# A graph layer on one Trainium2 core: scaling by single columns of scalars, all sums of squares on one engine, and batch statistics read from PSUM

## What was changed

- `scale` (GpSimd): one multiply of 128x512 by a broadcast of 4 columns of scalars becomes 4 multiplies of 128x128, each by one scalar per partition.
- Sums of squares: in each turn ScalarE squared the first 128 columns and VectorE the other 3 pieces; now VectorE does all 4.
- Last block's statistics: VectorE reads them from the PSUM banks, without bias, and adds the bias to the means. The 11 blocks before are merged ahead of that into one equivalent entry. ScalarE's copy of these banks into `hT` comes later: the first half after its statistics, the second behind the root.
- First turn: relus go in pieces of 128 and 384 columns, and TensorE starts on the first piece.
- TensorE's filler matmuls: 11 instead of 18, and they no longer wait for ScalarE's copy.

```diff
@@ -30,6 +30,7 @@
 T = 32
 YS = 4
 LAG_INV, LAG_ROOT = 2, 2
+FIRST_RELU = [(0, P), (P, NPB)]
 PEELED = 3
 FIRST = 4
 BATCHES = [(0, 4), (4, 8), (8, 12), (12, 16), (16, 17)]
...
@@ -144,7 +145,8 @@
         cnt1 = sb("cnt1", [P, Q + 1])
         inv = sb("inv", [P, Q + 1])
         hT = sb("hT", [P, 2, N])
-        stats = sb("stats", [P, 2, NB + 1, 6])
+        stats = sb("stats", [P, 2, NB + 2, 6])
+        mv0 = sb("mv0", [P, 2, 2])
         row0 = sb("row0", [1, NG, SLOTS], i32)
         dcols = sb("dcols", [P, NG, SLOTS], i32)
         dloc = sb("dloc", [P, NG, SLOTS])
...
@@ -444,12 +447,14 @@
             def scale(t, buf, b, n, q0, q):
 
                 pool.wait_ge(s_yrs, t + 1)
-                rs = yrs[buf][0:n, 0:q].unsqueeze(2).broadcast_to([n, q, DX])
-                pool.tensor_tensor(xc[0:n, ds(b * Q + q0, q), :], y[buf][0:n, 0:q, :], rs, ALU.mult).then_inc(s_yo, 1)
-
-
-            last_stage(pool, scale, NB - 1)
-            scale(*turn(NB, NB % YS))
+                for k in range(q):
+                    ins = pool.tensor_scalar(xc[0:n, b * Q + q0 + k, :],
+                                             y[buf][0:n, k, :], yrs[buf][0:n, k:k + 1], None, ALU.mult)
+                ins.then_inc(s_yo, 1)
+
+
+            for t in [*range(NB - 1), NB]:
+                scale(*turn(t, t % YS))
 
 
         @block.scalar
...
@@ -536,29 +541,29 @@
             act.activation(meanT[:, :], ps_ft[0:FP, :], ACT.Identity).then_inc(s_mTs, 1)
             for j in range(2):
                 hidden_out(2 * d + j + 1, j, seg[j][:, 0:LAST_N], slice(NB * NPB, N))
-            for j, bank in enumerate((seg[3], ps_h[0])):
-                hidden_out(2 * d + j + 3, j, bank[:, :], slice(d * NPB, NB * NPB))
-
+            act.wait_ge(s_st, 2 * NB + 1)
+            hidden_out(2 * d + 3, 0, seg[3][:, :], slice(d * NPB, NB * NPB))
 
             act.wait_ge(s_mv, 2)
             act.activation(sd[:, :], mv[:, :, 1], ACT.Sqrt, bias=eps[:, 0:1]).then_inc(s_sd, 1)
+            hidden_out(2 * d + 4, 1, ps_h[0][:, :], slice(d * NPB, NB * NPB))
 
             def relu_and_root(t, buf, b, n, q0, q):
 
                 act.wait_ge(s_y, t + 1)
 
-                for j in range(1 if isinstance(t, int) and t == 0 else 2):
+                if isinstance(t, int) and t == 0:
+                    for a, z in FIRST_RELU:
+                        act.activation(rT[0][:, 0, a:z], hT[:, 0, a:z], ACT.Relu, bias=bn_t[:, 0:1],
+                                       scale=bn_s[:, 0:1]).then_inc(s_r, 1)
+                    return
+                for j in range(2):
                     act.activation(rT[buf][:, j, 0:n * q], hT[:, j, ds(b * NPB + q0 * P, n * q)], ACT.Relu,
                                    bias=bn_t[:, j:j + 1], scale=bn_s[:, j:j + 1]).then_inc(s_r, 1)
                 lagging(t, buf, LAG_ROOT, root)
 
             def root(t, buf, b, n, q0, q):
 
-                if q > 1:
-                    act.wait_ge(s_ys, t + 1 + YS)
-                    act.activation(y_sq[buf][:, 0, :], y[buf][:, 0, :], ACT.Square,
-                                   accum_out=ssq[buf][:, 0:1]).then_inc(s_sq0, 1)
-                    act.wait_ge(s_sq0, t + 1 if not isinstance(t, int) or t < NB else t)
                 act.wait_ge(s_sq, t + 1)
                 act.activation(ysd[buf][0:n, 0:q], ssq[buf][0:n, 0:q], ACT.Sqrt, bias=eps[0:n, 0:1],
                                scale=1.0 / DX).then_inc(s_ysd, 1)
...
@@ -573,6 +578,7 @@
 
 
             act.wait_ge(s_bn, 5)
+            act.wait_ge(s_hs, 2 * NB + 4)
             last_stage(act, relu_and_root)
             root(*turn(TURNS - 2, (TURNS - 2) % YS))
             scale_last(*turn(NB - 1, (NB - 1) % YS))
...
@@ -697,11 +703,14 @@
 
             def second(t, buf, b, n, q0, q):
 
-                pe.wait_ge(s_r, 2 * t + 1)
-                if isinstance(t, int) and t == 0:
-                    pe.wait_ge(s_r0, 1)
+                first = isinstance(t, int) and t == 0
+                if not first:
+                    pe.wait_ge(s_r, 2 * t + 2)
                 pe.wait_ge(s_ys, t + 1)
                 for k in range(q):
+                    if first and k < len(FIRST_RELU):
+                        pe.wait_ge(s_r, k + 1)
+                        pe.wait_ge(s_r0, k + 1)
                     for j in range(2):
                         ins = pe.matmul(seg[buf][0:n, k * DX:(k + 1) * DX], rT[buf][:, j, k * n:(k + 1) * n],
                                         w2c[:, j, :], start=j == 0, stop=j == 1)
...
@@ -741,8 +750,7 @@
                 hidden_e(d, 0, seg[3])
                 hidden_e(d, 1, ps_h[0])
 
-                pe.wait_ge(s_hs, 2 * d + 5)
-                warm_up(18, ps_ft)
+                warm_up(11, ps_ft)
 
                 pe.wait_ge(s_w2, 2)
                 last_stage(pe, second)
...
@@ -1051,20 +1059,33 @@
             dve.wait_ge(s_mTl, 1)
             dve.tensor_copy(meanT_last[:, :], seg[2][0:FP, 0:LAST_N]).then_inc(s_mTls, 1)
             block_statistics(d - 1, 1)
+
+            dve.wait_ge(s_st, 2 * d)
+            for j in range(2):
+                dve.bn_aggr(mv0[:, j, :], stats[:, j, 0:d, :].rearrange("p b k -> p (b k)")).then_inc(s_mv0, 1)
+            dve.wait_ge(s_mv0, 2)
+            whole = stats[:, :, NB + 1, :].rearrange("p j (h k) -> p j h k", k=3)
+            dve.tensor_copy(whole[:, :, :, 1], mv0[:, :, 0:1].broadcast_to([P, 2, 2])).then_inc(s_whole, 1)
+            dve.tensor_scalar(whole[:, :, :, 2], mv0[:, :, 1:2].broadcast_to([P, 2, 2]), d * NPB / 2, None,
+                              ALU.mult).then_inc(s_whole, 1)
+            dve.memset(whole[:, :, :, 0], d * NPB / 2).then_inc(s_whole, 1)
             for j in range(2):
                 statistics(2 * d + j + 1, j, slice(NB * NPB, N), slice(NB, NB + 1))
 
             dve.memset(spare[:, 4:5], 0.0).then_inc(s_y, YS)
             dve.memset(spare[:, 5:6], 0.0).then_inc(s_ys, YS)
             dve.memset(spare[:, 6:7], 0.0).then_inc(s_yo, YS)
-            statistics(2 * d + 3, 0, slice(d * NPB, NB * NPB), slice(d, NB))
-
-
-            dve.wait_ge(s_st, 2 * NB + 1)
-            dve.bn_aggr(mv[:, 0, :], stats[:, 0, :, :].rearrange("p b k -> p (b k)")).then_inc(s_mv, 1)
-            statistics(2 * d + 4, 1, slice(d * NPB, NB * NPB), slice(d, NB))
+            for j, bank in enumerate((seg[3], ps_h[0])):
+                dve.wait_ge(s_h, 2 * d + 3 + j)
+                dve.bn_stats(stats[:, j, d, :], bank[:, :]).then_inc(s_st, 1)
+
             dve.wait_ge(s_st, 2 * NB + 2)
-            dve.bn_aggr(mv[:, 1, :], stats[:, 1, :, :].rearrange("p b k -> p (b k)")).then_inc(s_mv, 1)
+            means_of = stats[:, :, d, :].rearrange("p j (h k) -> p j h k", k=3)[:, :, :, 1]
+            dve.tensor_tensor(means_of, means_of, hb[:, :].unsqueeze(2).broadcast_to([P, 2, 2]),
+                              ALU.add).then_inc(s_whole, 1)
+            dve.wait_ge(s_whole, 4)
+            for j in range(2):
+                dve.bn_aggr(mv[:, j, :], stats[:, j, d:NB + 2, :].rearrange("p b k -> p (b k)")).then_inc(s_mv, 1)
             dve.wait_ge(s_mv, 2)
             dve.tensor_scalar(bn_nm[:, :], mv[:, :, 0], -1.0, None, ALU.mult).then_inc(s_bn, 1)
             dve.wait_ge(s_sd, 1)
...
@@ -1077,10 +1098,11 @@
                                          ALU.mult, ALU.add).then_inc(s_bn, 1)
 
             dve.wait_ge(s_bn, 5)
-            dve.tensor_scalar(bn_h[:, :], hT[:, 1, 0:NPB], bn_s[:, 1:2], bn_t[:, 1:2], ALU.mult,
-                              ALU.add).then_inc(s_bn, 1)
-            dve.wait_ge(s_bn, 6)
-            dve.tensor_scalar(rT[0][:, 1, :], bn_h[:, :], 0.0, None, ALU.max).then_inc(s_r0, 1)
+            for k, (a, z) in enumerate(FIRST_RELU):
+                dve.tensor_scalar(bn_h[:, a:z], hT[:, 1, a:z], bn_s[:, 1:2], bn_t[:, 1:2], ALU.mult,
+                                  ALU.add).then_inc(s_bn, 1)
+                dve.wait_ge(s_bn, 6 + k)
+                dve.tensor_scalar(rT[0][:, 1, a:z], bn_h[:, a:z], 0.0, None, ALU.max).then_inc(s_r0, 1)
 
             def finish(t, buf, b, n, q0, q):
...
@@ -1090,7 +1112,7 @@
                 dve.tensor_tensor(y[buf][0:n, 0:q, :], seg[buf][0:n, 0:q * DX].rearrange("p (q f) -> p q f", q=q),
                                   xc[0:n, ds(b * Q + q0, q), :], ALU.add).then_inc(s_ys, 1)
                 dve.wait_ge(s_ys, t + 1 + YS)
-                for k in range(1 if q > 1 else 0, q):
+                for k in range(q):
                     ins = dve.tensor_tensor_reduce(
                         out=y_sq[buf][0:n, k, :], in0=y[buf][0:n, k, :], in1=y[buf][0:n, k, :], scale=1.0,
                         scalar=0.0, op0=ALU.mult, op1=ALU.add, accum_out=ssq[buf][0:n, k:k + 1])
```

More of the change, by code:

```diff
@@ L263, in gnn_kernel @@
         s_sq = sem("s_sq")
-        s_sq0 = sem("s_sq0")
+        s_mv0 = sem("s_mv0")
+        s_whole = sem("s_whole")
         s_ysd = sem("s_ysd")
```

## What the kernel has to compute

```python
sums = segment_sum(edge_attr, col, num_segments=n)
cnt = segment_sum(ones, col, num_segments=n)
h = concatenate([x, sums / maximum(cnt, 1.0), u[batch]], axis=1) @ W1 + b1      # 6250 x 256
mu = mean(h, axis=0)
var = mean((h - mu) ** 2, axis=0)
h = relu((h - mu) * rsqrt(var + 1e-5) * gamma + beta)
y = x + h @ W2 + b2                                                             # 6250 x 128
out = (y - mean(y, axis=-1)) / sqrt(var(y, axis=-1) + 1e-5)
```

## Baseline

| what | value |
|---|---|
| time, median of 3 | 197.67 us (197.06 to 201.29) |
| profiled execution | 197.55 us, its span 195.7 us |
| mean granted TensorE clock | 0.985 |
| busy share of the span | PE 89%, VectorE 74%, ScalarE 49%, GpSimd 37% |
| last stage: first matmul, end of the last scaling | 162.65 us, 192.1 us |
| last stage: weight loads of successive turns start at | 168.24, 170.27, 172.31, 174.34 us |
| from the start of the eleventh block's add of x to the end of the last scaling | 185.0 to 192.1 us |

### One profiled run, no edit

How to read it: one execution, slowest core, us unless ns; L and a number is a source line. 1 busy time by engine, 2 the same in 40 slices (tenths; PEclk the granted TensorE clock), 3 DMA queues, 4 the chain that set the end, 5 groups by cost and what they waited for, 6 DMA issues and landing times.

```text
span 195.7 us, 9872 instructions
## 1 busy us (share of the span) xinstructions
PE 174.8 (89%) x3728; PEld 133.9 (68%) x3728; DVE 144.5 (74%) x492; ACT 95.6 (49%) x251; POOL 72.5 (37%) x75
## 2 busy tenths in 40 slices
PE   4977585899999999999999999999999998999840
PEld 1546585849778695958779595967868547998730
DVE  3659548778887888788787888788876374776781
ACT  3000062352745447173745537174643438999951
POOL 8800005344080714426090624417083300444550
PEclk9999969999999999999999999999999999999997
DMA  5999869995979999897989989997942000123332
GB/s 177 391 311 307 295 190 347 332 368 177 391 247 393 323 320 376 278 353 254 386 283 364 359 274 328 332 381 237 397 164 62 0 0 0 55 107 149 124 142 92
DMA packets 32465, 49.25 MB, mean 252 GB/s; under 512 B 1470, under 2 KB 29241, under 8 KB 32442
## 3 DMA queue, kind: packets, MB, share of 16 engines
q1 hardware_dynamic: 30896, 47.42, 70.3%
q10 hardware_dynamic: 1546, 1.54, 2.5%
HBM read 45.76 MB, written 3.20 MB: 250 GB/s over the span
## 4 chain that ended last, share of the span: by engine, by line
PE 74%; DVE 9%; issue 7%; ACT 4%; DMA 1%; DVEq 1%; ACTq 1%; SPq 0%
PE seg L614 40%; PE ps_h L647 11%; PE ps_h L652 10%; PE seg L706 6%; PE ps_h L669 3%; DVE onehot L841 2%; ACT ring L551 2%; DVE acc L964 2%; PE ps_h L587 2%; DMA low<-in_lowest 1%; ACT ring L559 1%; DVE stats L946 1%; DVE y L1090 1%; PE seg L603 1%; DVEq L953 0%
## 5 line engine op out<-in xcount | busy, mean ns | idle before, releaser
L614 PEld LDWEIGHTS seg<-onehot,ring 128*48 128x48 f32 (+1 forms) x3328 | 82.6, 126 | 20.9 <-issue 19.2
L614 PE MATMUL seg<-onehot,ring 128*48 128x52 f32 (+1 forms) x3328 | 87.8, 213 | 8.1 <-DVE acc L964 5.3
L964 DVE TENSOR_TENSOR acc<-acc,seg 113x40 f32 x208 | 40.4, 194 | 26.4 <-PE seg L614 16.9
L494 ACT ACTIVATE cnt_rows<-acc 17x512 f32 (+1 forms) x44 | 27.6, 627 | 52.9 <-DVE acc L964 52.5
L419 POOL TENSOR_TENSOR x_mid<-x_blk,x_mean 128x512 f32<-128x512 f32 x12 | 12.5, 1039 | 87.2 <-ACT x_junk L480 87.2
L841 DVE TENSOR_TENSOR onehot<-ps_ft,dloc 128x640 f32<-128x640 f32 (+1 forms) x60 | 41.1, 717 | 0.0
L706 PE MATMUL seg<-w2c,ring 128*128 128x128 f32 (+1 forms) x196 | 24.6, 280 | 2.4 <-ACT ring L551 1.8
L706 PEld LDWEIGHTS seg<-w2c,ring 128*128 128x128 f32 (+1 forms) x196 | 22.7, 191 | 4.7 <-issue 2.8
L431 POOL TENSOR_TENSOR meanT<-acc,inv_rows 113x512 f32<-113x512 f32 x11 | 23.4, 2127 | 2.9 <-DVE inv_rows L940 2.6
L487 ACT ACTIVATE hT<-ps_h,hb 128x512 f32 (+1 forms) x23 | 15.8, 688 | 15.3 <-PE ps_h L652 15.3
L647 PE MATMUL ps_h<-xT,w1x 128*128 128x512 f32 x44 | 21.7, 616 | 0.0
(11 more groups left out here) (107 smaller groups left out, 114.6 us busy)
## 6 DMA issues: line engine op xcount, KB each, us to landing
ring<-in_edge SPq DMA_DIRECT2D x37, 776.0 KB, 5.8
ring<-in_edge SPq DMA_DIRECT2D x11, 970.0 KB, 6.1
x_blk<-in_x SPq DMA_DIRECT2D x12, 256.0 KB, 4.2
out<-xc SPq DMA_DIRECT2D x11, 256.0 KB, 2.0
ring<-in_edge ACTq DMA_DIRECT2D x1, 970.0 KB, 5.3
dcols<-in_dst_cols SPq DMA_DIRECT2D x1, 408.0 KB, 5.3
xT_end<-in_xt SPq DMA_DIRECT2D x1, 309.0 KB
out<-xc SPq DMA_DIRECT2D x2, 128.0 KB, 2.9
```

Source lines behind the costliest of these rows:

```text
L494: ins = act.activation(cnt_rows[k:k + TC + 1, :], acc[CNT - TC:FP, ds(d * NPB, NPB)], ACT.Identity)
L614: ins = pe.matmul(seg[BANKS[j]][at:at + z - a, 0:WM], ring_s[j][s][:, a:z], streamed, start=s == 0, stop=s == SLOTS - 1)
L964: ins = dve.tensor_tensor(window, window, seg[BANKS[j]][0:FP, 0:W], ALU.add)
```

## Forecast, written ahead of the run

It took the chain into the last stage's first matmul, then the turns' pace (ScalarE), as bounds. Gains of 1.5 (start), 1.2 (turns) and 1.0 us (end) sum to 3.7: 197.67 becomes about 194.0 us, range 192.2 to 197.2.

## Measured

The edit cost 1.7% of the run time.

| | before | changed |
|---|---|---|
| time, median | 197.65 us | 200.82 us (200.77 to 203.84, 4 runs) |
| ratio to before | | 1.0167 (95% interval 1.0144 to 1.019) |
| end of the aggregation (first transpose of the last block's sums) | 149.36 us | 152.89 us |
| first matmul with W2 | 162.65 us | 164.72 us |
| first scaling on GpSimd | 168.12 us | 170.76 us |

A forecast was written before the change was run, and what follows sets the result against it.

The forecast's parts named there:

- the pace of the turns: In the last stage's turns: ScalarE sets 2.03 us each; without its 0.42 us of squares, at most 0.2 us gained.
- counter-case: Four GpSimd multiplies at 0.45 us shut out VectorE's squares; turn 2.6 us, end near 201.5 us; slower over 2%: 0.08.
- The gain in the turns: Last stage's turns, with ScalarE's squares moved to VectorE: 0.15 us for each of 8 turns, 1.2 us.
- the shorter end: At the kernel's end: shortening two hold-ups (0.87 and about 0.74 us) and ScalarE's squares should give 1.0 us.
- The earlier start: Last block's hidden layer to the last stage's first matmul: no 0.69 us copy, shorter merge, pieces; stage 1.5 us earlier.
- the merge of few entries: Last block's statistics, before the last stage: merging few entries is shorter, part of the 1.5 us earlier start.

## Looking back

### Why the prediction was wrong

The forecast was 194.0 us, 3.7 us less; measured were 200.82 us against 197.65, 3.2 us more.

**The step that failed is the pace of the turns, and the main cause is GpSimd's short multiplies, which the sum had left without a price.** The sum gave each turn's pace to TensorE (1.81 us) and VectorE and took it that GpSimd would fit in. But 46 multiplies of 128 columns by a scalar took 28.6 us in one unbroken row, 0.62 us each, so four take 2.5 us, and GpSimd, which had been idle half of each 2.03 us turn, became the engine that sets the pace. With the four short multiplies alone put into the kernel before, it became slower by a ratio of 1.0214 (1.0124 to 1.0304); with the one wide multiply of 1.04 us put back into the changed kernel, that took 196.16 us, a ratio to before of 0.9879 (0.9791 to 0.9967). From the end of the aggregation on the changed kernel takes 49.11 us, and with the wide multiply put back 44.75, 4.4 us less: all of the loss and more.

**Why four cost 2.5 us where one cost 1.04.** One scalar multiply of 512 columns took 1.56 us and one of 128 took 0.60: 0.32 us per 128 columns and 0.28 us per instruction. The tensor-tensor form took 1.04 us for 512 columns and 0.61 for 256: 0.21 us per 128 columns and about 0.18 per instruction. So both parts grew: three more instructions in each turn are 3 x 0.28 = 0.84 us, and the form is dearer by 0.52 us for 512 columns (1.56 against 1.04). Together they are 1.04 + 0.52 + 0.84 = 2.40 us, and multiplies that took longer (twelve of the 46 took 0.70 to 0.84 us, the median is 0.60) make the rest.

**The forecast's own counter-case had the right engine, with a wrong price and a wrong mechanism.** It said that four short multiplies might cost 0.45 us each, the price of a short add of two tensors, and shut VectorE's squares out meanwhile, 2.6 us a turn, which would end near 201.5 us. How the turns add up to that was not worked out: eight turns of 0.57 us more and a start 1.5 us earlier would give 200.7 us. The time came close by luck, for two errors offset each other. The scalar form takes 0.60 us and more, so that four make 2.5 us by themselves, and the squares were hardly shut out: 36 of 48 kept their 0.28 to 0.32 us, and twelve took 0.36 to 0.50. With the multiplies written in the form from which the price was taken, squares were shut out (0.37 to 0.47 us), but four multiplies took 1.57 us and a turn 2.1.

**The gain in the turns, 0.15 us each, and the shorter end, 1.0 us, together 2.2 us, came to 0.5 us once the wide multiply was put back.** With it, from the start of the first add of x to that of the eleventh it took 19.85 us, against 20.23 before, 0.4 us for the 1.2 that were counted; from there to the end of the last scaling 6.9 us instead of 7.1, 0.1 us or so for the 1.0 that was counted. With ScalarE's share of the squares put back as well, the adds took 20.23 us again, and the stretch from the first matmul to the end grew from 32.9 to 33.3 us. So taking the 0.42 us of squares per turn off ScalarE gave 0.4 us in all.

Part of the missing gain is that GpSimd's wide multiply holds up a square of VectorE: eight of the 48 squares of 128 rows took 0.47 to 0.92 us instead of 0.28. But that is the smaller part. With one multiply by a single scalar in its place, beside which the 48 squares of 128 rows took 0.28 to 0.29 us, the adds took 19.61 us, only 0.24 us less. In both kernels ScalarE, before it can take a turn's root, waits for VectorE to end the four squares (6.6 and 5.8 us in all, before 1.9), and its next relus, which TensorE waits for, stand behind that root in its program. The wait moved from ScalarE's own squares to VectorE's; how much of the gain it took, no run shows by itself. The Trainium skill (SBUF — State Buffer, section "Who interferes with whom") says that a VectorE instruction with two inputs in SBUF contends with a GpSimd instruction that reads SBUF, and that the port pair they share is locked exclusively. The trace with the wide multiply agrees (a square of 0.66 us that ends 0.15 us after the multiply); that with one scalar multiply of 1.56 us agrees only in part. There a square that started 0.11 us after a multiply took 0.72 us and ended 0.7 us before it, and those that started 0.65 us after one or later took 0.28 to 0.29 us wholly beside it.

**The earlier start came as forecast at the first matmul, but not for all of its reasons, and not all of it counted.** Reading the statistics from PSUM, merging early and splitting the first relu were put at 1.5 us; the first matmul came 1.5 us earlier (11.83 instead of 13.29 us after the aggregation), in the other kernels with this part 1.4 to 1.5. The statistics are complete 0.9 us earlier and the first piece of the relu brings 0.5; the merge of few entries, which was counted as shorter, brings nothing, since the bias is added ahead of it (0.56 us together, where the merge took 0.54). Only 1.1 us of the 1.5 reached the first add of x, since the rest of the first turn waits for the second piece, and 0.9 us the first scaling.

### What to carry to other kernels

Price every instruction that a change adds on the engine that it lands on, also on one that looks idle: an engine busy for 1.04 us of a 2.03 us turn has room for one more such instruction, not for four at 0.6 us. Cutting a wide operation into pieces costs the fixed part once per piece, and a different form of the instruction can have another price per column, so neither can be taken from the rows of the form it replaces. And work that is moved from a pacing engine to one with a little room need not bring what the busy times promise: here 0.42 us a turn less on ScalarE brought 0.4 us in all, and ScalarE then waited for the engine that had taken the work over.

### What was not expected of the hardware

- On GpSimd the multiply by one scalar per partition, with one tensor to read, costs more than a multiply of two tensors by a broadcast column: 1.56 against 1.04 us for 128x512. A column costs (1.56 - 0.60) / 384 = 2.5 ns in the scalar form and (1.04 - 0.61) / 256 = 1.7 ns in the other. The Trainium skill (GPSIMD Engine Reference, section 3.1 "Elementwise — side-by-side cycle accounting") gives about 2.6 cycles per element for an operation on two tensors, measured on an add; at the 1.2 GHz that it reckons with, that is an estimate of 2.2 ns a column. The rows of the multiply by a broadcast column stay below that, at 1.7 ns.
- The two forms differ in what they do to VectorE: beside the tensor-tensor form a square that meets a multiply ends 0.15 us after it (up to 0.92 us instead of 0.28), beside one scalar multiply of 1.56 us three squares ran at full speed, and only one that started 0.11 us after such a multiply took longer (0.72 us). With the short scalar multiplies, one square in four took 0.36 to 0.50 us, each of them started within 0.4 us of a multiply's start, and some multiplies too took longer (0.70 to 0.84 instead of 0.60 us). That the scalar form holds up squares only in its first part would fit both, but no run shows it: others that started as early kept their 0.29 us.
- The aggregation, in code that no experiment touched, ended between 149.4 and 155.7 us. Nearly all of that arose before 52 us; its cause stays open. Differences of a few us in whole times of single runs say nothing here without the trace.
